# Node projection: the next tile's transposes moved between a tile's projections, products two tiles behind, norms two tiles ahead

**Profile.** How to read it: one execution, slowest core, us unless ns; L and a number is a source line. 1 busy time by engine, 2 the same in 40 slices (tenths; PEclk the granted TensorE clock), 3 DMA queues, 4 the chain that set the end, 5 groups by cost and what they waited for, 6 DMA issues and landing times. The chain is left out here.

```text
span 9338.4 us, 128431 instructions
## 1 busy us (share of the span) xinstructions
PE 6472.4 (69%) x28206; PEld 4932.4 (53%) x28207; DVE 4652.1 (50%) x10731; ACT 3056.6 (33%) x7324; POOL 5768.4 (62%) x6163
## 2 busy tenths in 40 slices
PE   6848999899989897886899555554444454555552
PEld 3436666666666696775788344443333343344331
DVE  5757777777777757665677311111111131222225
ACT  1226665666566411111222133333333321111110
POOL 1136666666666404777772677777777767777762
PEclk9979999999999996776999777777776787777775
DMA  3246777777676533222676344443333341222215
GB/s 105 85 160 207 209 210 207 210 207 210 205 208 208 154 97 107 81 80 70 196 199 188 105 119 119 119 118 106 100 100 100 100 128 37 42 47 47 43 38 178
DMA packets 657993, 1226.09 MB, mean 131 GB/s; under 512 B 168190, under 2 KB 410034, under 8 KB 657685
## 3 DMA queue, kind: packets, MB, share of 16 engines
q0 software_dynamic: 296176, 717.44, 27.9%
q1 hardware_dynamic: 334087, 467.16, 16.1%
q10 hardware_dynamic: 27580, 39.79, 1.2%
HBM read 1087.91 MB, written 144.07 MB: 132 GB/s over the span
## 5 line engine op out<-in xcount | busy, mean ns | idle before, releaser
L928 POOL DMA_INDIRECT e_kv<-KV,e_idx x1712 | 1633.8, 954 | 756.3 <-issue 482.5
L2476 POOL DMA_INDIRECT s_x<-XN,s_idx x1712 | 1622.0, 947 | 589.7 <-issue 498.6
L2534 PE MATMUL s_psA<-s_x,s_oh 128*128 128x257 f32 x1712 | 661.9, 475 | 1125.0 <-DMA s_x<-XN,s_idx 1029.1
L2571 DVE TENSOR_TENSOR NS<-s_psA,NS 128x257 f32 x856 | 364.6, 426 | 1743.0 <-PE s_psA L2535 1742.8
L2895 POOL DMA_INDIRECT t_g<-G,t_idx x1024 | 1012.8, 989 | 311.3 <-issue 309.7
L1586 POOL DMA_INDIRECT SD<-o_pay,o_pos x880 | 924.6, 1051 | 318.1 <-issue 270.2
L2534 PEld LDWEIGHTS s_psA<-s_x,s_oh 128*128 128x128 f32 x1712 | 401.4, 242 | 1236.9 <-issue 1165.0
L1033 PE MATMUL e_psQ<-QA,e_oht 128*128 x3424 | 894.2, 407 | 199.8 <-issue 102.8
L1033 PEld LDWEIGHTS e_psQ<-QA,e_oht 128*128 128x128 f32 x3424 | 646.0, 198 | 368.6 <-issue 282.5
L3067 PE MATMUL t_psH<-t_xT,t_w 128*128 128x384 f32 (+1 forms) x1088 | 419.6, 552 | 359.0 <-ACT t_H L3045 338.5
L968 ACT ACTIVATE QA<-e_psA 128x264 f32 x856 | 332.8, 389 | 996.4 <-PE e_psA L1053 986.6
(11 more groups left out here) (597 smaller groups left out, 11845.9 us busy)
## 6 DMA issues: line engine op xcount, KB each, us to landing
o_dbf<-DBF SPq DMA_DIRECT2D x128, 512.0 KB
f_w<-in_L_ffn_Wd_dram SPq DMA_DIRECT2D x57, 1024.0 KB
e_relb<-REL SPq DMA_DIRECT2D x107, 512.0 KB, 5.7
o_dlo<-DLO SPq DMA_DIRECT2D x128, 256.0 KB
e_kv<-KV,e_idx POOLq DMA_INDIRECT x1712, 3.8
s_x<-XN,s_idx POOLq DMA_INDIRECT x1712, 2.8
YD<-t_y ACTq DMA_DIRECT2D x50, 512.0 KB, 2.7
h_yt<-YD SPq DMA_DIRECT2D x10, 2560.0 KB, 17.4
```

The costliest lines, as they stand in the source:

```text
L928: pool.indirect_dma_start(kv[:, s, t, :], None, k.KV, bass.IndirectOffsetOnAxis(ap=idx[:, s, t:t + 1], axis=0)).then_inc(kv_in[s][g], 16)
L2476: pool.indirect_dma_start(x[:, s, t, 0:C], None, k.XN2, bass.IndirectOffsetOnAxis(ap=idx[:, s, t:t + 1], axis=0)).then_inc(x_in[s], 16)
L2534: pe.matmul(psA[:, u % 4, 0:C + 1], oh[:, o, 2 * u, :], x[:, s, 2 * u, :], start=True, stop=False)
```

**Old kernel.**

| | before |
|---|---|
| time, median of 3 (lowest to highest) | 9349.59 us (9346.41 to 9358.27) |
| the profiled execution's own time | 9340.2 us |
| its span | 9338.4 us |
| mean granted TensorE clock, share of full speed | 0.825 |
| busy over the span: PE, DVE, ACT, POOL | 6472.4, 4652.1, 3056.6, 5768.4 us |
| first and last start of the `mixp` instruction (L426, x50) | 71.3 and 523.1 us |
| hence a tile's period in the first stage | (523.1 - 71.3) / 49 = 9.22 us |

**Reference program.**

```python
def _layernorm(x, axis=-1, eps=1e-05):
    m = jnp.mean(x, axis=axis, keepdims=True)
    v = jnp.var(x, axis=axis, keepdims=True)
    return (x - m) / jnp.sqrt(v + eps)
...
# graph attention: projections of all 6250 nodes, width 256
q = (h @ Wq + bq).reshape(n, HD, HEADS) * scaling
k = (h @ Wk + bk).reshape(n, HD, HEADS)
v = (h @ Wv + bv).reshape(n, HD, HEADS)
...
# mixing: the same nodes
qkv = x @ W_qkv + b_qkv
q, k, v = jnp.split(qkv, 3, axis=2)
q = q - jnp.mean(q, axis=2, keepdims=True)
k = k - jnp.mean(k, axis=2, keepdims=True)
q2 = q * q
k2 = k * k
q2s = jnp.sum(q2, axis=2, keepdims=True)
k2s = jnp.sum(k2, axis=2, keepdims=True)
k2 = _l2_normalize(k2 / (k2s + EPS_DIV), axis=-2)
q2 = _l2_normalize(q2 / (q2s + EPS_DIV), axis=-1)
kv = jnp.einsum('bnc,bnd->bcd', k2, v)
...
# the first line of the whole: both take the normed x
xn = _layernorm(x, axis=-1)
x = x + _L0_gnn_ref(xn, ...) + _L0_mix_ref(xn[None], ...)[0]
```

**Modification.**

`xn`, `xT`, `qrow` and `kvrow` get two buffers each. The three store semaphores become one for each buffer, and VectorE waits for the stores of two tiles ago instead of those of the last tile. On VectorE the normed rows of tile t+2 and the statistics of tile t+3 stand between the evacuation of the first PSUM bank and that of the others; before, the statistics of t+2 stood between `nmean` and the count, and the normed rows of t+2 at the tile's end. TensorE multiplies a tile's first 512 columns, then does the `psK` and `psN` products of tile t-2, then the transposes of tile t+1, then the other 1024 columns. ScalarE copies `xT` of tile t+2 after the squares of tile t. GpSimd takes the root of tile t+3 ahead of that for `q4` of tile t. The count stays on VectorE, right behind `nmean`.

```diff
-        kvrow = sb("kvrow", [P, KW])
+        kvrow = sb("kvrow", [P, 2, KW])
...
-        xn = sb("xn", [P, C])
+        xn = sb("xn", [P, 2, C])
...
-        xT = sb("xT", [P, KC, P])
-        qrow, mixp = sb("qrow", [P, C]), sb("mixp", [P, 2, 3 * C])
+        xT = sb("xT", [P, 2, KC, P])
+        qrow, mixp = sb("qrow", [P, 2, C]), sb("mixp", [P, 2, 3 * C])
...
-        stored_q, stored_kv, stored_v, stored_q2 = (sem(n) for n in ("stored_q", "stored_kv", "stored_v", "stored_q2"))
+        stored = [sem("stored0"), sem("stored1")]
+        stored_q2 = sem("stored_q2")
...
             def store(t, s):
                 after(sp, evac_done, t)
-                sp.dma_start(rows(k.Q, t), qrow[:]).then_inc(stored_q, 16)
-                sp.dma_start(rows(k.KV, t), kvrow[:]).then_inc(stored_kv, 16)
-                sp.dma_start(rows(k.MV, t)[:, C:2 * C], mixp[:, s, 2 * C:3 * C]).then_inc(stored_v, 16)
+                sp.dma_start(rows(k.Q, t), qrow[:, s]).then_inc(stored[s], 16)
+                sp.dma_start(rows(k.KV, t), kvrow[:, s]).then_inc(stored[s], 16)
+                sp.dma_start(rows(k.MV, t)[:, C:2 * C], mixp[:, s, 2 * C:3 * C]).then_inc(stored[s], 16)
                 after(sp, q2_done, t)
                 sp.dma_start(rows(k.MV, t)[:, 0:C], q2[:]).then_inc(stored_q2, 16)
             ring(sp, store)
-            after_dma(sp, stored_q, NT - 1)
-            after_dma(sp, stored_kv, NT - 1)
-            after_dma(sp, stored_v, NT - 1)
+            for s in range(2):
+                sp.wait_ge(stored[s], 48 * (NT // 2 + 1))
             after_dma(sp, stored_q2, NT - 1)
...
@@ -366,30 +374,23 @@
                 after(pool, var_ready, t)
                 pool.tensor_tensor(rstd[:], ve[:], k.neghalf[:], ALU.pow).then_inc(rstd_ready, 1)
 
-            def body(t, s, more):
-                if more:
-                    after(pool, xn_done, t + 1)
-                    load(t + 3, 1 - s)
+            def body(t, s):
+                if inside(t + 4):
+                    after(pool, xn_done, t + 2)
+                    load(t + 4, s)
+                if inside(t + 3):
+                    root(t + 3)
                 after(pool, sq_done, t)
                 pool.tensor_tensor(q4[:], q4s[:], k.half[:], ALU.pow).then_inc(q4_done, 1)
-                if more:
-                    root(t + 2)
             load(0, 0)
             load(1, 1)
             counts.pad(pool)
-            root(0)
-            after(pool, xn_done, 0)
-            load(2, 0)
-            root(1)
-            with pool.Fori(0, NT // 2 - 2) as j:
-                body(2 * j, 0, True)
-                body(2 * j + 1, 1, True)
-            body(NT - 4, 0, True)
-            after(pool, sq_done, NT - 3)
-            pool.tensor_tensor(q4[:], q4s[:], k.half[:], ALU.pow).then_inc(q4_done, 1)
-            root(NT - 1)
-            body(NT - 2, 0, False)
-            body(NT - 1, 1, False)
+            for t in range(2):
+                root(t)
+                after(pool, xn_done, t)
+                load(t + 2, t)
+            root(2)
+            pairs(pool, body)
             pool.wait_ge(norm_sb, 1)
             pool.tensor_tensor(cr[:], cn[:], k.half[:].to_broadcast([P, KC]), ALU.pow).then_inc(root_done, 1)
 
...
@@ -408,30 +409,30 @@
                 ln.end()
 
             def normed(t, s):
-                after(dve, xT_ps, t - 1)
+                after(dve, xT_ps, t - 2)
                 after(dve, rstd_ready, t)
-                dve.tensor_scalar(xn[:], xt[:, s, :], mv[:, 0:1], rstd[:, 0:1], ALU.subtract, ALU.mult).then_inc(xn_done, 1)
-
-            def tail(t, s, more):
+                dve.tensor_scalar(xn[:, s, :], xt[:, s, :], mv[:, 0:1], rstd[:, 0:1], ALU.subtract, ALU.mult).then_inc(xn_done, 1)
+
+            def tail(t, s):
                 mix.start(t)
-                after_dma(dve, stored_q, t - 1)
-                after_dma(dve, stored_kv, t - 1)
-                after_dma(dve, stored_v, t - 1)
+                flat = psP[:].rearrange("p a n -> p (a n)")
+                loaded(dve, stored[s], t, s, per=3)
+                after(dve, first_done, t)
+                dve.tensor_tensor(qrow[:, s], flat[:, 0:C], bcat[:, 0:C], ALU.add)
+                dve.tensor_tensor(kvrow[:, s, 0:C], flat[:, C:2 * C], bcat[:, C:2 * C], ALU.add).then_inc(first_free, 1)
+                if inside(t + 2):
+                    normed(t + 2, s)
+                if inside(t + 3):
+                    stats(t + 3, 1 - s)
                 after(dve, acc_done, t - 2)
-                flat = psP[:].rearrange("p a n -> p (a n)")
-                after(dve, first_done, t)
-                dve.tensor_tensor(qrow[:], flat[:, 0:C], bcat[:, 0:C], ALU.add)
-                dve.tensor_tensor(kvrow[:, 0:C], flat[:, C:2 * C], bcat[:, C:2 * C], ALU.add).then_inc(first_free, 1)
                 after(dve, proj_done, t)
                 dve.tensor_tensor(mixp[:, s, :], flat[:, 3 * C:W3], bcat[:, 3 * C:W3], ALU.add)
-                dve.tensor_tensor(kvrow[:, C:KW].rearrange("p (h d) -> p h d", h=HEADS)[:, :, 0:DK],
+                dve.tensor_tensor(kvrow[:, s, C:KW].rearrange("p (h d) -> p h d", h=HEADS)[:, :, 0:DK],
                                   flat[:, 2 * C:3 * C].rearrange("p (h d) -> p h d", h=HEADS),
                                   bcat[:, 2 * C:3 * C].rearrange("p (h d) -> p h d", h=HEADS), ALU.add).then_inc(evac_done, 1)
                 after(dve, evac_done, t)
                 mix(dve.tensor_reduce(mean[:], mixp[:, s, 0:2 * C].rearrange("p (a n) -> p a n", a=2), AX.X, ALU.add))
                 dve.tensor_scalar(nmean[:], mean[:], -1.0 / C, None, ALU.mult).then_inc(mean_done, 1)
-                if more:
-                    stats(t + 2, s)
                 counts.count(dve, t)
                 after(dve, sq_done, t)
                 mix(dve.tensor_scalar(s2e[:], s2[:], 1e-7, None, ALU.add))
@@ -449,8 +450,6 @@
                 after(dve, k2_done, t)
                 after(dve, q2_done, t)
                 mix.end()
-                if more:
-                    normed(t + 2, s)
             stats(0, 0)
             normed(0, 0)
             dve.wait_ge(w_in, 16 * 9)
...
                 dve.tensor_copy(wcat[:, a, 0:3 * C].rearrange("p (g h d) -> p g h d", g=3, h=HEADS), by_head(wraw[:, a, :]))
-            dve.memset(kvrow[:, C:KW].rearrange("p (h d) -> p h d", h=HEADS)[:, :, DK:D33], 1.0)
+            for i in range(2):
+                dve.memset(kvrow[:, i, C:KW].rearrange("p (h d) -> p h d", h=HEADS)[:, :, DK:D33], 1.0)
...
             stats(1, 1)
             normed(1, 1)
+            stats(2, 0)
             counts.convert(dve)
             pairs(dve, tail)
...
@@ -487,45 +488,56 @@
 
             def head(t, s):
                 after(act, xT_ps, t)
-                after(act, proj_done, t - 1)
-                act.activation(xT[:], psT[:], ACT.Copy).then_inc(xT_sb, 1)
-
-            def tail(t, s):
+                after(act, proj_done, t - 2)
+                act.activation(xT[:, s], psT[:], ACT.Copy).then_inc(xT_sb, 1)
+
+            def body(t, s):
                 step.start(t)
                 after(act, mean_done, t)
                 after(act, q2_done, t - 1)
                 step(act.activation(sq[:, 0, :], mixp[:, s, 0:C], ACT.Square, bias=nmean[:, 0:1], accum_out=s2[:, 0:1]))
                 step(act.activation(sq[:, 1, :], mixp[:, s, C:2 * C], ACT.Square, bias=nmean[:, 1:2], accum_out=s2[:, 1:2]))
                 act.activation(junk[:], sq[:, 0, :], ACT.Square, accum_out=q4s[:, 0:1]).then_inc(sq_done, 1)
+                if inside(t + 2):
+                    head(t + 2, s)
                 after(act, k2_done, t)
                 after(act, acc_done, t - 1)
                 after(act, sq_done, t)
                 act.activation(k4[:], k2[:], ACT.Square).then_inc(k4_done, 1)
                 step.end()
-            skewed(act, head, tail)
+            head(0, 0)
+            head(1, 1)
+            pairs(act, body, last=1)
 
         @block.tensor
         def _(pe):
             pe.wait_ge(w_in, 16 * 9)
             pe.wait_ge(w_turned, 1)
 
-            def head(t, s):
+            def turn(t, s):
                 after(pe, xn_done, t)
                 after(pe, xT_sb, t - 1)
                 for a in range(KC):
-                    last = pe.transpose(psT[:, a, :], xn[:, a * P:(a + 1) * P], k.ident[:])
+                    last = pe.transpose(psT[:, a, :], xn[:, s, a * P:(a + 1) * P], k.ident[:])
                 last.then_inc(xT_ps, 1)
+
+            def project(t, s, parts):
+                for g in parts:
+                    for a in range(KC):
+                        last = pe.matmul(psP[:, g, :], xT[:, s, a, :], wcat[:, a, g * 512:(g + 1) * 512],
+                                         start=(a == 0), stop=(a == KC - 1))
+                return last
+
+            def body(t, s):
                 after(pe, xT_sb, t)
                 after(pe, first_free, t - 1)
-                for g in range(3):
```

(40 more changed lines are left out.)

**Effect.** The edit hardly moved the run time (+0.25%).

The changed kernel takes 9370.49 us (median of 16 executions, 9357.18 to 9377.93); beside it on the same chip the kernel before took 9346.52 us (16 executions). The ratio is 1.0025, 95% interval 1.0017 to 1.0033: slower by about 24 us.

The account below looks back on a forecast made before the run. VectorE was taken to bound the stage; new gaps of 0.35, 0.2 and 0.1 us sum to +0.65 us a tile, x48 = +31 us, cut to +28 us: 9349.6 + 28 = about 9378 us, range 9350 to 9400.

Parts of the forecast that it names:

- Slower by over 0.2%: Whole kernel: the outcome given chance 0.68, against 0.23 for within 0.2% and 0.09 for faster by over 0.2%.
- VectorE bounds the stage and TensorE's new order relieves an engine that has slack: First stage: VectorE's work stays what it was, so the 9.22 us period can only move by VectorE's order.
- 0.35 us of new wait a tile for the squares: VectorE ahead of s2e: without the statistics s2e could start at 307.0 us, but squares come at about 307.35.
- 0.2 us a tile because the statistics stand right behind the `xn` they wait for: VectorE behind xn: a gap like the 0.32 us before xn where 0.05 us stood, +0.2 us a tile.
- 0.1 us a tile for the waits ahead of mixp: VectorE ahead of mixp: waits covered by a short instruction only, +0.1 us a tile.
- +0.65 us x48 = 31 us, and 28 us, where the new gaps overlap the loop's turn: First stage: sum of the new VectorE gaps over 48 tiles, slightly reduced for overlap; other stages keep their time.
- The 0.56 us ahead of qrow on every second tile are the loop's turn, not a store: VectorE ahead of qrow: 12.4 us idle in 400 us taken for the loop's turn, which stays.
- the path by which the change would have been faster: VectorE ahead of qrow: second buffers remove 12.4 us of store waits, new gaps hidden, 9337 us; faster by over 0.2%: 0.09.

**Why the prediction was right.**

The forecast was +28 us, 9378 us; measured were 9370.49 us and +24 us. "Slower by over 0.2%" had a chance of 0.68; measured were 0.25%, with an interval from 0.17 to 0.33%.

The main cause of the outcome is VectorE's new wait for ScalarE's squares. VectorE works in a fixed order; after `nmean` ScalarE needs until 2.3 to 2.4 us after `nmean`'s start for three squares before `s2e` may start. Before, VectorE filled that with the row statistics (about 1 us) and the count (1.8 us to the next start); the change took the statistics away, so `s2e` started 2.17 to 2.23 us after the count instead of 1.82 us. With only that wait shortened, so that `s2e` waits for the second square and the order stays as changed, the kernel took 9356.8 us (ratio to before 1.0002, against 1.0025 for the change), and the pair of tiles 18.91 us instead of 19.61: two thirds of the 1.09 us by which the pair had grown. With only the statistics put back between `nmean` and the count it took 9352.8 us (0.9997).

Point by point:

- "VectorE bounds the stage and TensorE's new order relieves an engine that has slack": right. With all of TensorE's reordering and the second buffers, but the statistics in their old place, the kernel is level with the one before, and the pair of tiles takes 18.57 us against 18.52. In the changed kernel TensorE idles up to 3.00 us ahead of a tile's first matmul, waiting for VectorE's `kvrow` (89.3 us in 400).
- "0.35 us of new wait a tile for the squares": measured 0.38 us (0.76 us a pair). This term carried the forecast and was sized well, by taking the start of GpSimd's root, which waits for the same squares, as the time when they are done.
- "0.2 us a tile because the statistics stand right behind the `xn` they wait for": too large, and the one term that was clearly wrong. It took the new gap to be like the 0.32 us idle ahead of `xn`; behind `xn` VectorE idles 0.10 us. The wait itself costs something: from `xn` to the statistics it is 0.51 us, from `xn` to a `mixp` that does not need it 0.32 us (with the statistics put back). But before the change 0.45 us already passed from `xn` to `qrow` on every tile without the loop's turn, and together with the step from `q2` the net is 0.03 us a tile.
- "0.1 us a tile for the waits ahead of mixp": 0.06 us.
- Left out of the sum: the step after `nmean` became shorter, by 0.1 us a tile (in the kernel the count has no wait ahead of it, and the statistics had two); and three steps whose instructions and waits are those of before (`kvrow` to the means, `r` to `k2`, `qn` to `q2`) became longer, by 0.18 us a tile together. The two nearly cancel each other (+0.07 us), so 0.38 + 0.03 + 0.06 + 0.07 = 0.54 us a tile came out where 0.65 stood.
- "+0.65 us x48 = 31 us, and 28 us, where the new gaps overlap the loop's turn": the 3 us taken off came out in size, by luck. The loop's turn took 0.06 us a pair less, about 1.4 us in all. The rest came from two ends that were not in the forecast: the stage lost 24.9 us over 45 tiles and another 2.6 us ahead of the first, and won 4.3 us on the last four. That VectorE's order makes the change slower, mainly through the squares, was not luck.
- "The 0.56 us ahead of qrow on every second tile are the loop's turn, not a store": borne out. With stores waited for two tiles back instead of one, the step from `q2` to `qrow` still alternates, 0.67 and 1.13 us. And behind the loop, where the last four tiles are written out one after another, nothing alternates: the step takes 0.69 us at the loop's exit and then 0.45, 0.45 and 0.44 us. So the second store buffers had nothing to remove, and the path by which the change would have been faster was closed.

On the gap behind an instruction that the next one waits for, the Trainium skill, page "VectorE: DVE Perf Modes", section "The DRAIN you can't avoid", gives a measurement: eight `tensor_copy` with a semaphore after each took the same time as eight with one only after the last. No run here repeats that pair, as `xn` raises its semaphore in every kernel. What these runs show is the wait on it: behind the same `xn`, `mixp` started after 0.32 us without a wait for `xn`, and the statistics after 0.51 us with one (first the changed kernel with the statistics put back, then the changed kernel).

```profile
304.41 0.41 DVE L414 TENSOR_SCALAR xn<-xt,mv,rstd 128x256 f32<-128x256 f32 x1
304.73 0.95 DVE L427 TENSOR_TENSOR mixp<-psP,bcat 128x768 f32<-128x768 f32 x1
```

```profile
308.18 0.41 DVE L414 TENSOR_SCALAR xn<-xt,mv,rstd 128x256 f32<-128x256 f32 x1
308.69 0.43 DVE L406 BATCH_NORM_STATS2 st<-xt 128x6 f32<-128x256 f32 x1
```

**What to carry to other kernels.**

When an engine sends work to another one and waits for it in a fixed order, whatever stands between the sending and the wait is paid for already; moving it elsewhere costs what the stretch then lacks. Here the statistics (about 1.1 us with their gaps) left a stretch that needs 2.3 to 2.4 us of filling and had 3.0 to 3.1, only 0.7 us too much, and 0.4 us a tile were lost. Before you reorder one engine to relieve another, look at which of them waits: second buffers and an earlier transpose bought idle time on TensorE and nothing in the end. The wait should also be no wider than what is read behind it: waiting for two squares instead of three gave back 0.35 us a tile in the changed order.

**What the runs showed of the hardware that was not expected.**

- A VectorE step can become longer though its instruction and its written waits are the same: `qn` to `q2` went from 0.39 to 0.47 us, and `kvrow` to the means from 0.52 to 0.64 us on every second tile, in the changed loop body and not in the old one. The first is there too with the statistics put back (0.47 us). What makes the two loop bodies differ was not tried and stays open.
- Part of such steps hangs on the loop itself. The last tiles are written out behind it, where a wait compares with a constant, and inside the loop with a register's value, followed by a nop. The operations and the semaphores are the same. In the changed kernel's last tile of the loop and in one of those behind it, `r` to `k2` takes 0.42 us and 0.20 us:

```profile
520.37 0.17 DVE L439 RECIPROCAL r<-s2e 128x2 f32<-128x2 f32 x1
520.79 0.41 DVE L441 TENSOR_SCALAR k<-sq,r,valid 128x256 f32<-128x256 f32 x1 [0.26 <-DVE r L439]
...
529.35 0.17 DVE L439 RECIPROCAL r<-s2e 128x2 f32<-128x2 f32 x1
529.55 0.41 DVE L441 TENSOR_SCALAR k<-sq,r,valid 128x256 f32<-128x256 f32 x1
```

  Likewise `qn` to `q2` takes 0.47 us in the loop and 0.25 us behind it, `kvrow` to the means 0.52 to 0.64 and 0.45 us, and in the kernel before the three go from 0.42, 0.39 and 0.52 us to 0.20, 0.25 and 0.45 us. In the changed kernel the three add up to about 0.6 us a tile, as much as the change lost. Which part the register of the wait, the nop and, for `k2`, a column address taken from the loop's counter have in it was not separated.
- Taking 1.9 us of VectorE work out of every tile left the changed kernel's pair of tiles where it was (19.65 us against 19.61), and took 1.3 us from the old one's 18.52 us. An engine's busy time (76 us in 100 with the counts, 57 us without) says little about what its work costs; the wait that ends last says it.
